# First norm's rows reloaded on GpSimd's queue, residual and statistics spread over passes, running maximum taken later in a unit

### What does this kernel compute?

```python
def attn(x, ...):                     # linear recurrence over time, 256 complex states
    Bu = einsum('btd,nd->btn', x, gamma * B)
    H  = scan(h -> A * h + Bu)
    return Re(H C^T) + D * x

def ffn(x, norm_w, w_gv, w_out):      # both products: int8-like rows, ternary weights
    h = rmsnorm(x) * norm_w
    value, gate = split(bitlinear(h, w_gv))        # 2 x 8192 columns from 2048
    return x + bitlinear(value * silu(gate), w_out)

def bitlinear(x, w):
    q = round(x * 127 / max|x|_row) / (127 / max|x|_row)
    t = clip(round(w / mean|w|), -1, 1) * mean|w|
    return q @ t.T

x = layernorm(x + attn(x))            # first norm
x = layernorm(x + ffn(x))             # second norm, the output
```

### What was edited?

Four things are edited. The loads of `Z` for groups 1 to 3 leave SyncE's queue and go to GpSimd's, each behind the output store of the same tile. The root, the columns of scale and shift, and `final` of a group move from the group's fourth following iteration (n % 8 == 3) to its sixth (n % 8 == 5). The four residuals of each half are done two and two around a `take`, and the statistics one tile per iteration in n % 8 = 1 to 4 instead of two tiles in 1 and two in 2; the last group's half statistics come at the end of n = 31. In the second stage the running maximum and minimum of the previous unit are taken after `g11` instead of before `c11`.

```diff
@@ sync_program
         for n in range(32):
             c, kq, du = n // 8, n % 8 // 2, n % 2
-            if n % 8 == 4 and c:
-                for i in range(4):
-                    s.wait_ge(*when("out", c - 1, i))
-                    s.dma_start(out=Z[i], in_=x1sp[c * 4 + i]).then_inc(*landed(f"d_z{i}", "z1", c, i))
             if n >= 1 and n + 1 < 32:
@@ pool_program, for c in range(NC - 1)
                 g.dma_start(out=out_h[k * 128:(k + 1) * 128, :], in_=Z[i]).then_inc(
                     *landed(f"d_out{i}", "out", c, i))
+            for i in range(4):
+                g.wait_ge(*when("out", c, i))
+                g.dma_start(out=Z[i], in_=x1sp[c * 4 + 4 + i]).then_inc(*landed(f"d_zb{i}", "z1", c + 1, i))
@@ act_program
-            if n % 8 == 3 and c:
+            if n % 8 == 5 and c:
                 for i in range(4):
                     root2(c - 1, i)
...
-            if n % 8 == 3 and c:
+            if n % 8 == 5 and c:
                 for i in range(4):
                     final(c - 1, i)
@@ vec_program, unit j
             qadd(j + 1, 0)
-            if j:
-                after()
-                if j == 1:
-                    v.tensor_copy(MX, H2).then_inc(*did("vec"))
-                    v.tensor_copy(MN, H2).then_inc(*did("vec", "mxn", j - 1))
-                else:
-                    v.tensor_tensor(MX, MX, H2, OP.max).then_inc(*did("vec"))
-                    v.tensor_tensor(MN, MN, H2, OP.min).then_inc(*did("vec", "mxn", j - 1))
             v.wait_ge(*when("mm", j, 2))
             v.wait_ge(*when("s1", j))
             v.tensor_tensor(BS1[j % 2], BS1[j % 2], pair(2), OP.add).then_inc(*did("vec", "c11", j))
...
             wadd(j, 2)
             qadd(j + 1, 1)
+            if j:
+                after()
+                v.tensor_tensor(MX, MX if j > 1 else H2, H2, OP.max).then_inc(*did("vec"))
             wadd(j, 3)
             wabs(j, 4)
             qadd(j + 1, 2)
+            if j:
+                after()
+                v.tensor_tensor(MN, MN if j > 1 else H2, H2, OP.min).then_inc(*did("vec", "mxn", j - 1))
@@ vec_program, iteration n
             if n % 8 == 7:
                 after()
-                for i in range(4):
-                    residual(c, 0, i)
-                if c == 3:
-                    after()
-                    v.wait_ge(*when("fin", 2, 3))
-                    for i in range(4):
-                        half_stats(i, 0)
-            if n % 8 == 0 and c:
-                after()
-                for i in range(4):
-                    residual(c - 1, 1, i)
+                residual(c, 0, 0)
+                residual(c, 0, 2)
             if n:
                 take(n, 6, n % 2, 1, 0, "a21a", f1)
...
-            if n % 8 == 1 and c:
-                last_stats(c - 1, 0)
-                last_stats(c - 1, 1)
-            if n % 8 == 2 and c:
-                last_stats(c - 1, 2)
-                last_stats(c - 1, 3)
-            if n % 8 == 3 and c:
+            if n % 8 == 7:
+                residual(c, 0, 1)
+                residual(c, 0, 3)
+            if n % 8 == 0 and c:
+                residual(c - 1, 1, 0)
+                residual(c - 1, 1, 2)
+            if 1 <= n % 8 <= 4 and c:
+                last_stats(c - 1, n % 8 - 1)
+            if n % 8 == 5 and c:
                 for i in range(4):
                     last_cols(c - 1, i)
             take(n, 2, 2, 0, 0, "a11b", False)
             if more and not even:
                 combos2(m + 1, False)
+            if n % 8 == 0 and c:
+                residual(c - 1, 1, 1)
+                residual(c - 1, 1, 3)
+            if n == 31:
+                after()
+                v.wait_ge(*when("fin", 2, 3))
+                for i in range(4):
+                    half_stats(i, 0)
             if n % 8 == 4 and c + 1 < NC:
                 diag2(c + 1)
```

### What did one profiled run look like?

How to read it: one execution, slowest core, us unless ns; L and a number is a source line. 1 busy time by engine, 2 the same in 40 slices (tenths; PEclk the granted TensorE clock), 3 DMA queues, 4 the chain that set the end, 5 groups by cost and what they waited for, 6 DMA issues and landing times.

```text
span 3199.1 us, 39031 instructions; the slowest of 8 cores (3181.4 to 3199.1 us)
## 1 busy us (share of the span) xinstructions
PE 2609.9 (82%) x11812; PEld 1187.2 (37%) x11812; DVE 2217.0 (69%) x2449; ACT 1732.3 (54%) x2004; POOL 1056.4 (33%) x1360
## 2 busy tenths in 40 slices
PE   2444544099999999999999999999699998979986
PEld 1222221044444444444444444444244443434432
DVE  1735637067777767888888888787776866857755
ACT  4465574777777767777777777777211121111110
POOL 3234232000000006888878788887100000000000
PEclk9766766599999999999999999999899999999998
DMA  9898895977777755566666666655564475574472
GB/s 260 261 316 264 270 316 202 330 224 239 242 236 244 240 182 173 189 199 199 198 192 196 199 196 195 194 189 186 199 220 178 178 245 203 184 256 177 171 244 79
DMA packets 163279, 693.01 MB, mean 217 GB/s; under 512 B 22272, under 2 KB 24576, under 8 KB 146560
## 3 DMA queue, kind: packets, MB, share of 16 engines
q1 hardware_dynamic: 134352, 581.43, 56.0%
q0 software_dynamic: 28720, 109.08, 10.6%
HBM read 598.15 MB, written 96.47 MB: 217 GB/s over the span
## 4 chain that ended last, share of the span: by engine, by line
PE 41%; DVE 24%; issue 11%; DMA 10%; ACT 9%; POOL 3%; SPq 1%; DVEq 1%; ACTq 0%; POOLq 0%
PE ps L719 23%; PE ps L783 15%; DMA arena<-wg 6%; DMA arena<-h2sp 2%; ACT arena L535 2%; PE ps L686 2%; DVE arena L1089 2%; DVE arena L1002 2%; ACT arena L532 2%; DVE arena L1200 1%; DMA out<-arena 1%; DVE arena L1078 1%; ACT arena L428 1%; DVE arena L1213 1%; ACT arena L553 1%
## 5 line engine op out<-in xcount | busy, mean ns | idle before, releaser
L719 PE MATMUL ps<-arena 128*128 128x512 f16 x7168 | 1570.2, 382 | 57.3 <-ACT arena L585 50.1
L719 PEld LDWEIGHTS ps<-arena 128*128 128x128 f16 x7168 | 703.1, 98 | 923.6 <-issue 96.7
L783 PE MATMUL ps<-arena 128*128 128x512 fp8e4 x3584 | 796.6, 385 | 90.7 <-DVE arena L1200 75.8
L783 PEld LDWEIGHTS ps<-arena 128*128 128x128 f16 x3584 | 353.2, 99 | 534.9 <-issue 129.5
L601 ACT ACTIVATE arena<-arena 128x2048 f16<-128x2048 f32 x64 | 122.3, 1910 | 537.5 <-DVE arena L1160 537.5
L532 ACT ACTIVATE arena<-arena 128x1024 f16<-128x1024 f32 x256 | 292.0, 1141 | 83.6 <-DVE arena L1013 59.1
L1200 DVE TENSOR_TENSOR arena<-arena,ps 128x1024 f32<-128x1024 f32 x192 | 234.4, 1221 | 138.5 <-PE ps L783 125.5
L1002 DVE TENSOR_TENSOR arena<-arena 128x1024 f16<-128x1024 f16 x256 | 197.2, 770 | 183.8 <-ACT arena L535 183.6
L394 POOL DMA_DIRECT2D h2sp<-arena x128 | 92.9, 726 | 672.2 <-DVE arena L1068 585.7
L428 ACT ACTIVATE arena<-arena 128x1024 f32<-128x1024 f32 x256 | 268.8, 1053 | 78.3 <-DMA arena<-wg 75.9
L535 ACT ACTIVATE arena<-arena 128x1024 f16<-128x1024 f32 x256 | 290.2, 1134 | 0.0
(11 more groups left out here) (161 smaller groups left out, 3024.3 us busy)
## 6 DMA issues: line engine op xcount, KB each, us to landing
arena<-wg SPq DMA_DIRECT2D x512, 512.0 KB, 5.8
arena<-wo SPq DMA_DIRECT2D x256, 512.0 KB, 4.4
arena<-wcb SPq DMA_DIRECT2D x32, 2048.0 KB, 8.9
arena<-wca SPq DMA_DIRECT2D x32, 1536.0 KB, 8.1
h2sp<-arena POOLq DMA_DIRECT2D x128, 256.0 KB, 4.0
arena<-h2sp SPq DMA_DIRECT2D x64, 512.0 KB, 9.3
x1sp<-arena POOLq DMA_DIRECT2D x16, 1024.0 KB, 11.2
wcb<-arena POOLq DMA_DIRECT2D x128, 128.0 KB, 2.9
```

What stands on the lines that cost most here:

```text
L719: r = t.matmul(dst[:, u * 512:(u + 1) * 512], lhs(j, p)[:, kt * 128:(kt + 1) * 128], operand(OPS[p], u)[:, kt * 512:(kt + 1) * 512], start ...
L783: r = t.matmul(dst[:, u * 512:(u + 1) * 512].rearrange("p (c n) -> p c n", c=2), x_[:, (mm * 2 + u) * 128:(mm * 2 + u + 1) * 128], w_, sta ...
```

### How long did it take before?

| what | before |
|---|---|
| median of 3 runs, us | 3203.84 (lowest 3203.68) |
| the profiled execution, us | 3200.83 |
| its span in the trace, slowest core, us | 3199.1 |
| spans of the 8 cores, us | 3181.4 to 3199.1 |
| PE, DVE, ACT, POOL busy, share of the span | 82%, 69%, 54%, 33% |
| matmuls of the second stage (L719) | 7168, 1570.2 us busy, 57.3 us idle before them |
| matmuls of the last stage (L783) | 3584, 796.6 us busy, 90.7 us idle before them |

### What happened to the run time?

Change in run time: -0.86%.

| what | before | changed |
|---|---|---|
| median, us | 3204.3 | 3174.53 |
| ratio of the changed kernel to the one before | | 0.9914, 95% interval 0.9898 to 0.9929 |
| profiled execution, us | 3200.83 | 3172.45 |
| its span, slowest core, us | 3199.1 | 3170.8 |
| start of the first transposes of the last stage, us | 2272.75 | 2286.70 |

The change wins 0.9%, not the 2.3% that was forecast. The last two lines of the table, from the slowest core of either profile, say where the time went: the last stage became 42 us shorter, and the second stage ended 14 us later. The means over the eight cores agree: 925.1 to 881.7 us, and 2264.2 to 2279.3 us.

A forecast was written before the change was run, and what follows sets the result against it. TensorE was taken to bound both later stages, so only its gaps could be won: 30 us in the second plus 40 in the last, 70 off 3203.8, or 3133, given as 3130 us; range 3090 to 3176.

The forecast's parts named there:

- behind them, maximum and minimum fall into VectorE's waits for ScalarE: Second stage: moved behind the operations SiLU needs, they fill VectorE's idle time; 30 of 50.1 us of TensorE's waits return.
- ScalarE then meets GpSimd's blocks sooner: Second stage: the reason given why only 30 of the 50.1 us come back.
- the 50 us that the prediction put down to the place of the maximum: Second stage: TensorE's 50.1 us of waits behind ScalarE's copy of a product, traced to maximum and minimum standing ahead.
- 43 from the queue: Last stage: taking the reload off SyncE's queue ends waits of up to 14.6 us in three groups, about 43 us.
- 12 from spreading: Last stage: spreading residuals and statistics returns some 12 us of the remaining waits for additions from PSUM.
- 15 for late rows: Last stage: loss charged because storing and reloading four tiles must fit into about 45 us; 15 us in all.
- the charge of 5 us a group: Last stage: loss expected in each of three groups from reloaded rows arriving late after the store, 5 us each.
- The other way the time could end: Store and load crowd weight loads, rows over 30 us late, next unit's weights delayed: about 3270 us; slower by over 2%: 0.03.

### Why was the prediction right in the last stage's sum and wrong in the second stage?

**The main cause of the measured 0.9%.** The last stage became 42 us shorter, as TensorE's waits for the additions from PSUM fell from 75.8 to 39.4 us; the second stage became 14 us longer, as the moved running maximum and minimum changed what runs beside GpSimd's combine of `w_out` and put that combine on the path. With the maximum and minimum alone put back, the kernel took 3163.9 us (ratio 0.986) against 3174.5 (0.9914).

**The step that failed: "behind them, maximum and minimum fall into VectorE's waits for ScalarE", worth 30 us.** Its first half was right: ScalarE's wait for VectorE ahead of SiLU fell from 137.7 to 0.5 us. What the prediction passed over in half a sentence ("ScalarE then meets GpSimd's blocks sooner") was the new bound. Before, GpSimd spent 64.5 us of 1300 to 2240 us waiting for VectorE's sum, so it had slack; in the changed kernel 0.6 us, and ScalarE waits 113.0 us for GpSimd. The slack went as each combine got slower: its operations took 2.2 us above their shortest times instead of 1.4, or 76 us more over some 100 combines. With the maximum and minimum put back it was 1.4 us again. What changed is what runs beside them: VectorE's operations with a PSUM input, beside which GpSimd's lose only 7 ns in the mean, ran beside it for 140 us before and for 68 us after, and the sum of two SBUF tiles that feeds the combine for 35 and then 114 us. A unit takes 26.4 us (34 units from 1351.65 to 2249.68 us) where the kernel before took 25.9 (35 units from 1331.58 to 2237.18).

Three runs show it. With the three casts of a combine left out, in the new order, TensorE ran units 23 to 62 without a gap and the kernel took 3102.2 us: with a lighter GpSimd VectorE's new order costs nothing. With the casts left out in the old order, ScalarE still waited 128.3 us ahead of SiLU, but TensorE lost only 13.4 us behind its copy, and the kernel took 3113.4 us. So most of the 50 us that the prediction put down to the place of the maximum hung on GpSimd's work already in the kernel before; the new place alone is worth about 11 us, and only with a lighter GpSimd. With the two running operations of the changed kernel replaced by ones of equal length that read a single SBUF tile, it took 3103.8 and 3108.2 us, with 4.8 us of such waits: what hurts is what these operations take from GpSimd, not their time on VectorE.

**The last stage: the sum was right, its parts were not.** The forecast was 40 us (43 from the queue, 12 from spreading, less 15 for late rows); measured, 42. That the two agree is in part luck. With only the reload moved to GpSimd's queue, the kernel before took 3193.7 us (ratio 0.9954, 15 us in all, and 11 us in the last stage alone, from 925.1 to 914.5 us in the mean of the eight cores), where the prediction had 43 less 15: the three waits shrank from over 14 to over 10 us. On GpSimd's queue, too, the reload competes with the loads of stored `H2`, as the run without it shows (below). That is the charge of 5 us a group that was mis-sized: over 10 us a group in that run. The rest of the 42 us, about 30, came with the later norm and the spread work, which no run separates. In TensorE's waits, the pair at each group's edge (3.24 and 2.80 us at the first) became one of 1.19 us, 15 us over three groups where 12 were forecast; and of the reload's crowding two waits of 9.31 and 9.15 us are left instead of three, as the third group's reload now falls at the stage's end. Dropping the reload altogether from the changed kernel took it to 3159.8 us (ratio 0.9855), without the long waits. What was late was not the reloaded rows, as the prediction had it, but the loads of `H2`: VectorE waited up to 13.8 us for those with the reload, up to 4.4 us without it.

The Trainium skill, "DMA: Bandwidth & Descriptors", section "Issuing engines are not separate DMA queues", states that transfers started by different engines run on the same 16 DMA engines and interleave. The run with only the queue changed agrees: waits of over 10 us stayed where three of 14.3 us looked removable.

**The other way the time could end** (slower, by late rows and delayed weights) came in a smaller size: the crowding cost over 9 us in two groups, not 30 in three, and the second stage was delayed by 14 us, through GpSimd.

### What carries over to other kernels?

Before moving work out of the way of an engine that waits, ask who is next: another engine that waits for the one you rearrange (here GpSimd, 64.5 us) may be the next bound, and it will then run beside other work than before. On VectorE and GpSimd look at what runs side by side: put VectorE's operations with two SBUF inputs where GpSimd is idle and those with a PSUM input where it works. A transfer put on another queue escapes the order of the first, not the traffic.

### What did the runs show of the hardware?

The interference of VectorE and GpSimd was worth more than expected: in the changed order 58 us of TensorE's waits hung on two operations of some 1.4 us each in a unit, the running maximum and minimum (62.8 us with them, 4.8 with reductions of one SBUF tile, equally long, in their place). VectorE's operations with a PSUM input did not stretch (means of 1207 to 1225 ns before and after the change), nor did those reductions (1486 ns in the mean of 37 units).

A long wait can cost more than its length. After the 6.64 us gap at 1450 us of the changed kernel the granted clock of TensorE was 0.54 for the next 3.5 us, almost all at the lower of its two levels (1.2 of 2.4 GHz), and then full. The columns are the stretch, its length, TensorE's busy time and count, clock, DMA share and GB/s:

```profile
1456.80:1460.30 3.50, 3.47 (x9) 0.54 0.79 198
1460.30:1463.80 3.50, 3.50 (x18) 1.00 0.77 228
```

Nine matmuls instead of 18 ran in the first stretch. The 112 matmuls of that unit took 25.88 us where a unit without a wait of that kind takes 24.33, so the gap cost 8.2 us, not 6.6. After the wait of 1.83 us at 1955 us a unit still took 24.33 us.
